# Attention stage of a two-layer MoE transformer kernel: sixteen batches written out instead of two loops over pairs

**Trace summary.** The page is one execution under the profiler, slowest core; times in us unless marked ns, Lnnn a source line. Parts: engine busy times, 40 slices in busy tenths (PEclk is TensorE's granted clock), DMA queues, the critical chain, the costliest instruction groups (busy, mean ns, idle before and its releaser), DMA issues. The chain is left out here.

```text
span 2589.3 us, 37681 instructions
## 1 busy us (share of the span) xinstructions
PE 2222.8 (86%) x10760; PEld 1242.3 (48%) x10760; DVE 1304.4 (50%) x3466; ACT 1015.8 (39%) x1836; POOL 710.9 (27%) x718
## 2 busy tenths in 40 slices
PE   6878399984999898999999999999727999999990
PEld 2565266651333332334333333333326888888880
DVE  5556533313777576676777676677472111111115
ACT  2223112210555454555565555556502223233222
POOL 4114223323111001112123331323112334334335
PEclk9988699995999899999999999899958999999995
DMA  4327434427232232222234423234005666666664
GB/s 160 116 94 234 147 111 104 112 33 178 35 59 47 48 60 51 35 50 36 31 45 59 59 39 45 43 51 59 9 8 167 189 174 190 189 174 190 190 187 134
DMA packets 198682, 255.26 MB, mean 99 GB/s; under 512 B 21168, under 2 KB 176816, under 8 KB 196464
## 3 DMA queue, kind: packets, MB, share of 16 engines
q1 hardware_dynamic: 177968, 224.89, 34.1%
q0 software_dynamic: 20544, 28.33, 6.1%
HBM read 161.95 MB, written 52.67 MB: 83 GB/s over the span
## 5 line engine op out<-in xcount | busy, mean ns | idle before, releaser
L1782 ACT ACTIVATE att_prob<-att_ps 128x512 f32<-128x512 f32 x1024 | 599.5, 598 | 526.1 <-PE att_ps L1643 283.2
L1929 DVE CUSTOM_DVE_ANT_0 att_junk<-att_pm,bias 128x512 bf16<-128x512 f32 x512 | 344.2, 687 | 182.6 <-PE att_pm L1626 178.2
L1640 PE MATMUL att_ps<-att_qstack,att_kstack 99*128 99x512 bf16 x1024 | 397.7, 389 | 35.9 <-issue 26.2
L1925 DVE TENSOR_REDUCE att_tops<-att_pm 128x1 f32<-128x512 f32 x512 | 341.3, 684 | 159.0 <-PE att_pm L1626 154.0
L1626 PE MATMUL att_pm<-att_kstack,att_qstack 96*128 96x512 bf16 x1024 | 401.5, 393 | 12.2 <-DVE att_tops L1925 4.9
L1199 PE MATMUL exL_po<-exL_w,exL_hid 128*128 128x256 f32 x1696 | 379.4, 382 | 17.7 <-DVE exL_ys L1266 8.9
L1183 PE MATMUL exL_ph<-exL_xgT,exL_w 128*128 128x256 f32 (+2 forms) x1504 | 387.9, 413 | 5.7 <-ACT exL_hid L1216 3.0
L1216 ACT ACTIVATE exL_hid<-exL_ph,exL_b 128x256 f32<-128x256 f32 (+2 forms) x376 | 186.7, 501 | 439.4 <-PE exL_ph L1183 422.6
L1199 PEld LDWEIGHTS exL_po<-exL_w,exL_hid 128*128 128x128 f32 x1696 | 317.9, 190 | 70.7 <-issue 14.4
L1183 PEld LDWEIGHTS exL_ph<-exL_xgT,exL_w 128*128 128x128 f32 x1504 | 269.0, 191 | 109.9 <-issue 59.8
L1149 POOL DMA_INDIRECT sum<-exL_ys,exL_put x106 | 175.1, 1651 | 420.5 <-DVE exL_ys L1266 248.0
(11 more groups left out here) (310 smaller groups left out, 2403.2 us busy)
## 6 DMA issues: line engine op xcount, KB each, us to landing
exL_w<-in_L_W SPq DMA_DIRECT2D x94, 1024.0 KB, 5.1
att_qstack<-att_q SPq DMA_DIRECT2D x192, 128.0 KB, 5.9
kstack<-pick_k SPq DMA_DIRECT2D x48, 256.0 KB, 3.2
att_kstack<-kstack SPq DMA_DIRECT2D x16, 768.0 KB, 7.5
att_kstack<-att_k SPq DMA_DIRECT2D x96, 128.0 KB, 4.6
exL_b<-in_L_b SPq DMA_DIRECT2D x47, 128.0 KB, 5.3
values<-pick_vals SPq DMA_DIRECT2D x8, 574.0 KB, 4.5
att_vals<-values SPq DMA_DIRECT2D x8, 574.0 KB, 3.8
```

The costliest lines, as they stand in the source:

```text
L1640: mm = pe.matmul(ps[i % 2][:], stack["k"][par][0:KR + 3, h, kc * P:(kc + 1) * P], stack["q"][par][0:KR + 3, h, :], start=True, stop=me.self_)
L1782: act.activation(prob[i % PROBS][:], ps[i % 2][:], ACT.Exp, scale=SCALE).then_inc(s["p_ready"], 1)
L1925: ins = dve.tensor_reduce(tops[g % 2][:, t, j:j + 1], pm[i % TOPS][:], AX.X, ALU.max)
L1929: ins = dve.tensor_tensor_reduce(junk[:, i % TOPS, :], pm[i % TOPS][:], G["bias"][0][:, t, :], 1.0, -BIG / 2, ALU.add, ALU.max, tops[g % 2 ...
```

**Starting point.**

| what | value |
|---|---|
| time, median of 3 runs | 2591.42 us (2586.67 to 2592.35) |
| the profiled execution | 2591.02 us, span 2589.3 us |
| mean granted TensorE clock | 0.932 |
| busy over the span | PE 86%, PEld 48%, DVE 50%, ACT 39%, POOL 27% |
| DMA queues named "instruction" | q8 80 packets, 1.31 MB; q14 90 packets, 0.74 MB |

**Reference program.**

```python
x = x + L0_xattn(layernorm(x), ctx, ctx)          # gated, attention-free
x = x + L0_ffn(layernorm(x))                      # 8 experts, each takes 512 tokens
x = x + L1_xattn(layernorm(x), ctx, ctx, mask)    # "cross": 8 batches, keys from ctx
x = x + L1_ffn(layernorm(x))                      # its attention is "self": 8 batches

# cross, one batch:
masked = where(mask, q @ k.T * SCALE, -1e9); w = softmax(masked); y = (w @ v) @ Wo.T
# self, one batch:
att = softmax(q @ k.T / sqrt(16)) @ v @ Wo + bo
u = x + layernorm(att, ln1_g, ln1_b); probs = softmax(u @ gate_w + gate_b)
```

**Change tried.** Both loops become Python loops, so each of the sixteen batches is code of its own, all counts at waits and all offsets are constants, and the counters of the two chains of GpSimd and VectorE simply run on. In a chain, the empty instruction (`alone`) behind a wait was emitted only where the count was a register; there it is gone now. Elsewhere `alone` stands as it did.

```diff
             before(Where(-1, False, None, False, start=True))
-            batch(Where(0, False, None, False), 0)
-            with eng.Fori(0, (B - 2) // 2) as pair:
-                batch(Where(pair * 2 + 1, False, False, False), 1)
-                batch(Where(pair * 2 + 2, False, False, False), 0)
-            batch(Where(B - 1, False, False, True), 1)
-            batch(Where(0, True, False, True), 0)
-            with eng.Fori(0, (B - 2) // 2) as pair:
-                batch(Where(pair * 2 + 1, True, True, True), 1)
-                batch(Where(pair * 2 + 2, True, True, True), 0)
-            last = Where(B - 1, True, True, None)
-            batch(last, 1)
+            for rows in range(B):
+                batch(Where(rows, False, False if rows else None, rows == B - 1), rows % 2)
+            for rows in range(B):
+                last = Where(rows, True, rows > 0, None if rows == B - 1 else True)
+                batch(last, rows % 2)
             behind(last.me, {bank: last.base(bank) + len(last.names(bank)) for bank in "ad"})
...
-                PPER = {False: 6 + 1, True: 12 + 1 + 2}
-                start = {}
-
                 def batch(w, par):
-                    rows, self_, _ = w.me
-                    if not isinstance(rows, int):
-                        chain.base, chain.n = (rows - 1) * PPER[self_] + start[self_], 0
-                    elif rows == B - 1:
-                        chain.base, chain.n = start[self_] + (B - 2) * PPER[self_], 0
                     if not w.last:
...
```

More of the change, by code:

```diff
@@ L1873, in batch @@
                         keep(w.next, 1 - par)
[L1874 to L1877, removed]
                 def behind(last, after):
@@ L2048, in before @@
                         cut_maxima(w.next, 1, 1, k)
-                VPER = {False: 5 * NG + 1, True: 4 * NG + 1 + 6}
-                start = {}
                 def batch(w, par):
[L2054 to L2058, removed]
                     for g in range(NG):
@@ L2088, in batch @@
                                 max_step(w.next, g - 2, n)
[L2089 to L2092, removed]
                 def behind(last, after):
```

**Effect.** The edit saved 1.5% of the run time.

| what | before | after |
|---|---|---|
| median of 4 runs | 2591.89 us (2586.67 to 2593.3) | 2551.61 us (2546.3 to 2558.75) |
| profiled execution, span | 2591.02, 2589.3 us | 2554.52, 2552.7 us |
| mean granted clock | 0.932 | 0.935 |
| instructions executed | 37681 | 33556 |

The ratio is 0.985, 95% interval 0.982 to 0.988: faster by 40 us. The time lies in the forecast range and 2 us from the forecast.

What follows compares the result with a forecast made beforehand. TensorE was taken to bound the attention, losing time at loop jumps. Two cross jumps at 25 us, self jumps 8 us and register work 4 us summed to 37 us, from 2591 to 2554 us, range 2536 to 2572.

Steps and rivals of the forecast that it cites:

- TensorE sets the pace: Attention: TensorE's matmuls run back to back nearly all batch, so only opening gaps there or slowing its matmuls matters.
- A cross jump costs 12.6 us, two cost 25 us: Cross loop: a stretch with a jump has 59 exponentials instead of 70, 11 steps of 1.14 us lost.
- The keys' packets delay the fetch: Loop heads: instructions are fetched anew behind the 1.5 MB key load; 10.6 us gap in cross, 3.8 us in self.
- The self jumps give 8 us: Self loop: its two jumps hold about 5 us of the 26.2 us idle, some 8 us with half clock.
- the register work 4 us: Both loops: constant counts and missing empty instructions shorten sequencers mostly covered by TensorE; 4 us, an estimate.
- the step that the self loop costs what its gaps on TensorE and the half clock behind them cost: Self loop: two jumps cost about 5 us of gaps, some 8 us with the half clock behind them.
- The way to the other side: Four cross boundaries without a jump: key load delays straight code's fetch, 12.6 us each, 2641 us; slower given 0.04.
- The argument that the middle of a pair already ran through such a load without a gap: Cross loop, between a pair's two batches: same key load, no gap before the change; spoke against the 2641 us outcome.

**Why the prediction was right.**

The forecast was 2554 us (2536 to 2572); 2551.6 us was measured.

**The main cause.** At each of the four jumps back of the attention's two loops, TensorE had no instructions until those of the loop's head had been fetched. Written out, the attention jumps nowhere, and the gaps, 26.2 us in four pieces, are gone. That this was the fetch, and not the jump or the register arithmetic at the head of a turn, is shown by one run: with both loops, their jumps and their register counts kept and only a prefetch hint added, the gaps vanished too, and the time fell from 2589.7 to 2565.2 us (ratio 0.9897, 0.9874 to 0.9921). No packet of the instruction queue q8 landed from 850 to 1155 us there, against 19 before. A jump that needs no new packets is free without a hint too: with the cross batches alone written out, the two jumps of the self loop left no gap on TensorE, and no q8 packet landed around them. The Trainium skill says the same in "Runtime: NRT & Kernel Launch", section "Instruction fetch mechanics": a taken branch to code outside the blocks that the engine holds has to fetch the target by DMA before it can go on. The trace agrees, with 10.6 us for one such jump and none where no packet landed.

**TensorE sets the pace (right).** A cross batch of the written-out kernel takes 73.3 us each time, and the time a gap cost came out whole in the distance between batches.

**A cross jump costs 12.6 us, two cost 25 us (right).** The distances of the key loads give 12.9 us for each, 10.6 us of idle time and 2.3 us of matmuls at half clock behind it, where the granted clock had fallen to 0.5 during the gap. With the hint, these 25.8 us came back while registers and jumps stayed.

**The keys' packets delay the fetch (right in kind, too strong in size).** The prediction read the difference between 10.6 us in cross and 3.8 us in self as the queueing behind the 1.5 MB of keys. With that load moved behind the restart of the matmuls, and both loops kept, the gap fell to 6.5 us. The medians fell by 7 us, but the ratio (0.9986, 0.997 to 1.0003) does not tell that from nothing. So 4.1 us of a gap are the keys', and 6.5 us are the jump's own. Likely the instructions wait behind the keys' packets: no q8 packet landed between 864 and 871 us, while the keys kept the DMA engines 91% busy. Why the jump's own part is 6.5 us in cross and 3.8 and about 1.5 us in self stays open; in windows of 18 us, four q8 packets land around a cross jump and three around a self jump. It is no constant of the loop either: with the key load moved, the second self jump left no gap.

**The self jumps give 8 us, the register work 4 us (the sum near, but not by the mechanism given for self).** In cross, a batch without a jump became 0.4 us shorter, 73.7 to 73.3 us, and kept those 73.7 us with the hint; for twelve batches that would be 5 us. In self the two traces show 5 us net, for jumps and registers together, while TensorE still falls to half clock for some microseconds at several batch boundaries without any jump, and not at the same ones in both traces. With only the cross batches written out the kernel took 2562.8 us (2553 to 2575), which puts the self loop at 11 us by the medians, with a wide spread. But in that kernel the self jumps left TensorE no gap, and its five self batches from the first store to the sixth took 393.4 us all the same, against 392.2 before, 383.6 written out and 382.2 with the hint. So the step that the self loop costs what its gaps on TensorE and the half clock behind them cost is not borne out, and what else costs the 10 us is open; VectorE was idle for "issue" there for 2.5 and 2.3 us. Beside the two cross jumps, 10.8 us of the gain are left by the profiled spans and 14.5 us by the medians, against the 12 us forecast. That the two terms meet this is in part luck, since 2.3 us of it lie behind the last store, where nothing was changed.

**The way to the other side (did not happen).** Straight code could have met the key load at every boundary at 12.6 us each. It did not: the key load goes out at 862.05 us in the written-out kernel and the matmuls run through it. Moving the load 10 us later there changed nothing that the runs can tell apart (2554.5 us, against 2551.6). The argument that the middle of a pair already ran through such a load without a gap was the right one.

**What to carry to other kernels.**

A hardware loop with a long body (here some 145 us of work) can pay for its jump each turn, but does not have to: the same self loop, unhinted, had gaps on TensorE in one kernel and none in another. Look in the waits of the critical engine for "issue" with as many times as there are jumps back: that idle time, and the half-clock matmuls behind it, is what writing the loop out, or a prefetch hint at its head, can bring. If the loop has to stay, keep large transfers off the moment of the jump as well; that shortened the gap by 4 us, though the times alone do not show it. Do not count on the removed register work: in cross it was 0.4 us in 73.7.

**What the runs showed of the hardware.**

- The jump back cost TensorE 10.6 us with 1.5 MB of other traffic on the DMA engines, 6.5 us with almost none, and nothing with a hint given some 145 us ahead.
- The kernel with hinted jumps fetched less than the one without: 42 packets (0.69 MB) on q8 against 80 (1.31 MB) before and 65 (1.06 MB) written out. The difference lies in the second and third turns: from 850 to 1155 us and from 1445 to 1765 us none landed at all, so these turns, of some 145 us in cross and 155 us in self, ran without new q8 packets.
- Without a hint it can be the same. With only the cross batches written out, no q8 packet landed over the two jumps of the self loop (1445 to 1775 us), and neither left a gap on TensorE. In the kernel before, with the same loop, 18 landed in that window and the gaps were 3.8 and 1.5 us. What decides between the two was not tested.
- Behind a gap of 3.8 us TensorE's granted clock was 0.5, and behind a cross gap of 6.5 us it stayed there for some 6 us more. Yet in the self batches the clock also fell where there was no gap of that kind, and at other boundaries in another kernel; what sets it off there is open.
- A loop of a single turn left no register work in the program, so it can't serve to measure such work.
